# Routed experts written out tile by tile, 39 tiles, target rows carried in the loaded tile

**Profile.** How to read it: one execution, slowest core, us unless ns; L and a number is a source line. 1 busy time by engine, 2 the same in 40 slices (tenths; PEclk the granted TensorE clock), 3 DMA queues, 4 the chain that set the end, 5 groups by cost and what they waited for, 6 DMA issues and landing times.

```text
span 635.4 us, 14575 instructions
## 1 busy us (share of the span) xinstructions
PE 547.9 (86%) x3636; PEld 340.0 (54%) x3637; DVE 401.2 (63%) x1150; ACT 344.1 (54%) x1010; POOL 368.1 (58%) x741
## 2 busy tenths in 40 slices
PE   0199999769938999925999999999999999999974
PEld 0166777536624555512565565656656656556531
DVE  6127888747312333314488888888888888888842
ACT  0136888522203544414577677677676776776620
POOL 4205767625762444424166776777767767777543
PEclk9998999769977999965699999999999999999985
DMA  8912225400113222100000000000000000000000
GB/s 186 150 49 69 69 69 158 114 1 33 56 50 52 66 66 66 58 22 22 5 10 18 10 17 12 13 17 8 17 17 8 17 17 8 17 12 5 10 8 8
DMA packets 45037, 25.56 MB, mean 40 GB/s; under 512 B 14895, under 2 KB 42321, under 8 KB 45010
## 3 DMA queue, kind: packets, MB, share of 16 engines
q1 hardware_dynamic: 35090, 19.62, 12.4%
q0 software_dynamic: 2304, 4.74, 2.3%
q10 hardware_dynamic: 7616, 0.88, 1.3%
HBM read 15.74 MB, written 10.10 MB: 41 GB/s over the span
## 4 chain that ended last, share of the span: by engine, by line
PE 51%; DVE 1%; ACT 1%; POOL 1%; issue 1%; DMA 0%; POOLq 0%; DVEq 0%
PE bank L1084 11%; PE bank L1038 11%; PE bank L1029 7%; PE bank L1049 7%; PE bank L1025 3%; PE bank L1058 2%; PE bank L1093 2%; PE bank L1072 1%; PE bank L1016 1%; PE bank L1067 1%; PE bank L1076 1%; PE bank L1012 1%; DVE picked L1263 1%; ACT SC L1119 1%; PE bank L1089 1%; PE bank L1063 1%
## 5 line engine op out<-in xcount | busy, mean ns | idle before, releaser
L1127 ACT ACTIVATE PRT<-bank 77x512 f32<-77x512 f32 x128 | 74.8, 584 | 24.0 <-PE bank L1038 22.1
L1038 PE MATMUL bank<-cst,SC 128*77 128x128 f32 x512 | 83.4, 287 | 0.7 <-ACT SC L1119 0.7
L1084 PE MATMUL bank<-w,xn3T 128*128 128x512 f32 x128 | 75.8, 676 | 2.4 <-DVE picked L1263 2.0
L1038 PEld LDWEIGHTS bank<-cst,SC 128*77 128x77 f32 x512 | 61.3, 154 | 16.2 <-issue 14.8
L1119 ACT ACTIVATE SC<-SC,low 128x77 f32<-128x77 f32 x256 | 67.4, 346 | 2.9 <-DVE low L1209 2.8
L743 POOL DMA_INDIRECT routed<-ys,to x40 | 38.3, 957 | 51.4 <-DVE ys L939 51.4
L1195 DVE TENSOR_TENSOR SC<-bank,biasQ 128x616 f32<-128x616 f32 x64 | 51.1, 798 | 18.1 <-PE bank L1029 17.1
L1049 PE MATMUL bank<-PRT,VP 77*32 77x128 f32 x1024 | 55.4, 289 | 0.0
L1263 DVE TENSOR_TENSOR picked<-bank,OH 128x512 f32<-128x512 f32 x64 | 44.3, 692 | 15.2 <-PE bank L1084 11.8
L1029 PE MATMUL bank<-KB,QT 32*128 32x308 f32 x256 | 53.2, 493 | 0.0
L1202 DVE TENSOR_REDUCE top<-SC 128x8 f32<-128x616 f32 x64 | 50.5, 788 | 1.1
(11 more groups left out here) (212 smaller groups left out, 1251.7 us busy)
## 6 DMA issues: line engine op xcount, KB each, us to landing
sorted_x<-blank SPq DMA_DIRECT2D x10, 258.0 KB, 4.4
xs<-sorted_x SPq DMA_DIRECT2D x40, 64.0 KB, 1.9
X<-in_x SPq DMA_DIRECT2D x4, 512.0 KB, 7.3
wgu<-in_wgu SPq DMA_DIRECT2D x16, 128.0 KB
y<-routed SPq DMA_DIRECT2D x32, 64.0 KB, 1.8
out<-res SPq DMA_DIRECT2D x32, 64.0 KB, 1.6
ctxT<-in_ctxT SPq DMA_DIRECT2D x16, 77.0 KB, 1.9
mask<-in_mask SPq DMA_DIRECT2D x16, 77.0 KB, 2.0
```

Source lines behind the costliest of these rows:

```text
L1038: last = nc.tensor.transpose(bP[c % 2][0:SK, j * 128:j * 128 + 128], SC[u][:, c * HG + j, :], ident)
L1084: nc.tensor.matmul(bF[:, :], xn3T[u][:, :], w2[:, k * HT:(k + 1) * HT, :], start=True, stop=True).then_inc(s["f"], 1)
L1127: nc.scalar.activation(PT[c % 2][:, :], bP[c % 2][0:SK, :], ACT.Copy if c * HG < HH else ACT.Exp).then_inc(s["pTs"], 1)
```

**Old kernel.**

- time, median of 3 runs: 635.67 us (631.46 to 645.11)
- the profiled execution's own time: 637.23 us
- its span: 635.4 us, mean granted clock of TensorE 0.924
- busy over the whole span: PE 547.9, DVE 401.2, POOL 368.1, ACT 344.1 us
- 200 to 260 us (inside the loop over tiles): PE busy: 18.69, 18.63, 19.10 us of each 20, clock 1.00
- the same, POOL: 9.67, 9.49, 9.85 us of each 20

**Computes.**

```python
logits = x_ @ router.T
idx = jnp.argmax(logits, axis=-1)
onehot = jax.nn.one_hot(idx, router.shape[0], dtype=x.dtype)
u = jnp.einsum('bc,ehc->ebh', x_, up)
g = jnp.einsum('bc,ehc->ebh', x_, gate)
h = jax.nn.silu(g) * u
ye = jnp.einsum('ebh,ech->ebc', h, down)
y = jnp.einsum('ebc,be->bc', ye, onehot)
ys = jax.nn.silu(x_ @ w_gate_s.T) * (x_ @ w_up_s.T) @ w_down_s.T
return (y + ys).reshape(b, t, c)
# around it:
x = x + jnp.tanh(g_ffn[0]) * _L0_ffn_ref(_layernorm(x, axis=-1), ...)
```

**Modification.** The loop is replaced by code for 39 tiles, one after the other, with constant semaphore values. A tile is loaded with its 129th column, into one of four buffers, and VectorE casts that column tile by tile; the fetch of all target rows ahead of the loop is gone, and a buffer is loaded again only after that cast. TensorE's order within a tile's slot is now: up product of tile t, transpose of tile t+2, down product of tile t-2, transposes of the hidden rows of tile t-1. The word with the experts holds four tiles and is loaded every fourth tile, just before the transpose. The banks of PSUM are dealt out otherwise, and the wait for the shared expert's last addition moves to the first two down products.

```diff
-NTILE = 40
+NTILE = B * S // 128 + E - 1
+PER_WORD = 4
+WORDS = -(-NTILE // PER_WORD)
...
-    xs = [sb(f"xs{u}", [128, D]) for u in two]
-    targets = sb("targets", [128, NTILE])
+    xs = [sb(f"xs{w}", [128, D + 1]) for w in range(WAYS)]
-    bX, bH, bHT, bY = bank[0:2], bank[2:4], bank[4:6], bank[6:8]
+    bX, bH, bHT, bY = bank[6:8], bank[0:2], bank[2:4], bank[4:6]
...
         @block.sync
-            def load(t, u):
-                wait(sp, e["xT"], t - 1)
-                sp.dma_start(xs[u][:, :], rows(sorted_x, t, slice(0, D))).then_inc(l_x[u], 16)
-            pipeline(sp, NTILE, [(load, 0)])
+            for t in range(NTILE):
+                wait(sp, e["xT"], t - WAYS + 1)
+                wait(sp, e["to"], t - WAYS + 1)
+                sp.dma_start(xs[t % WAYS][:, :], sorted_x[128 * t:128 * t + 128, :]).then_inc(l_x[t % WAYS], 16)
...
         @block.gpsimd
-            pool.wait_ge(s_to, 1)
             for t in range(NTILE):
+                pool.wait_ge(e["to"], t + 1)
                 pool.wait_ge(e["ys"], t + 1)
...
         @block.tensor
-            def lookup(i):
-                now[0] = nc.tensor.value_load(turn_experts[0:1, bass.ds(i, 1)], min_val=0, max_val=E ** (2 * TILES) - 1)
-            def expert(place):
-                return ((now[0] >> (3 * place)) & (E - 1)).with_bounds(min_val=0, max_val=E - 1)
+            def lookup(t):
+                i, place = divmod(t, PER_WORD)
+                if place == 0:
+                    words[i] = nc.tensor.value_load(tile_experts[0:1, i:i + 1], min_val=0, max_val=E ** PER_WORD - 1)
+                w = words[i]
+                of = (w >> (3 * place)) if place else w
+                experts[t] = (of & (E - 1)).with_bounds(min_val=0, max_val=E - 1)
...
-            pipeline(pe, NTILE, [
-                (rows_T, 0), (down_e, DOWN), (hidden_T, 3), (up, UP)], TILES, begin=lookup)
+            for t in range(-2, NTILE + 2):
+                if 0 <= t < NTILE:
+                    up(t)
+                if 0 <= t + 2 < NTILE:
+                    lookup(t + 2)
+                    rows_T(t + 2)
+                if 0 <= t - 2 < NTILE:
+                    down_e(t - 2)
+                if 0 <= t - 1 < NTILE:
+                    hidden_T(t - 1)
...
         @block.scalar
-            act.wait_ge(s_scat, 16 * B)
-            with nc.allow_non_contiguous_dma(reason="one number of each row"):
-                act.dma_start(targets[:, :], sorted_x.rearrange("(t p) d -> p t d", p=128)[:, :, D]).then_inc(l_targets, 16)
-            pipeline(act, NTILE, [(rows_T, 0), (hidden_T, 3), (silu, 1)])
+            for t in range(-2, NTILE + 1):
+                if 0 <= t < NTILE:
+                    silu(t)
+                if 0 <= t + 2 < NTILE:
+                    rows_T(t + 2)
+                if 0 <= t - 1 < NTILE:
+                    hidden_T(t - 1)
...
         @block.vector
-            dve.wait_ge(l_targets, 16)
-            nc.vector.tensor_copy(to[:, :], targets[:, :]).then_inc(s_to, 1)
+            def place(t):
+                dve.wait_ge(l_x[t % WAYS], 16 * (t // WAYS + 1))
+                nc.vector.tensor_copy(to[:, t:t + 1], xs[t % WAYS][:, D:D + 1]).then_inc(e["to"], 1)
-            pipeline(dve, NTILE, [(result, 2), (product_e, 0)], WAYS)
+            for t in range(NTILE + 2):
+                if t < NTILE:
+                    product_e(t)
+                    place(t)
+                if t >= 2:
+                    result(t - 2)
```

More of the change, by code:

```diff
@@ L27 @@
 B, S, D = 32, 128, 128
+SPARE = 512
 SK = 77
@@ L34 @@
 T = 8
-NTILE = 40
[L36 to L40, removed]
+NTILE = B * S // 128 + E - 1
+SLOTS = -(-NTILE * 128 // SPARE) * SPARE
+PER_WORD = 4
+WORDS = -(-NTILE // PER_WORD)
 PAIR = 2
@@ L215, in build @@
         slot = sb("slot", [128, B], U32)
-        turn_experts = sb("turn_experts", [1, TURNS], I32)
+        tile_experts = sb("tile_experts", [1, WORDS], I32)
         s_w = sem("s_w")
@@ L677, in feed_forward_0 @@
     rankrow, segments, tilestart = (m[k] for k in ("rankrow", "segments", "tilestart"))
-    slot, turn_experts, sorted_x, routed = (m[k] for k in ("slot", "turn_experts", "sorted_x", "routed"))
+    slot, tile_experts, sorted_x, routed = (m[k] for k in ("slot", "tile_experts", "sorted_x", "routed"))
     wgs, wus, wds, wgu, wdn = (m[k] for k in ("wgs", "wus", "wds", "wgu", "wdn"))
@@ L690, in feed_forward_0 @@
     past = sb("past", [1, NTILE, E])
-    tef = sb("tef", [1, DOWN + NTILE + 2 * TILES])
-    packed = sb("packed", [1, TURNS])
+    tef = sb("tef", [1, WORDS, PER_WORD])
+    packed = sb("packed", [1, WORDS])
     two, WAYS = range(2), 4
@@ L709, in feed_forward_0 @@
     s = sems("f", "hid silu hT down add")
-    l_x = [sem(f"e_x{u}") for u in two]
-    l_targets = sem("e_targets")
-    s_to = sem("e_to")
+    l_x = [sem(f"e_x{w}") for w in range(WAYS)]
     st_y = [sem(f"e_y{w}") for w in range(WAYS)]
-    e = sems("e", "xT xTs h silu hid hT hTs y ys")
+    e = sems("e", "xT xTs h silu hid hT hTs y to ys")
     NC = B * S // 512
@@ L717, in feed_forward_0 @@
     bRank, bCount = bank[6], bank[7]
-    bX, bH, bHT, bY = bank[0:2], bank[2:4], bank[4:6], bank[6:8]
-    rows = lambda t, i, k: t.rearrange("(t p) d -> t p d", p=128)[bass.ds(i, 1), :, k].rearrange("o p d -> (o p) d")
+    bX, bH, bHT, bY = bank[6:8], bank[0:2], bank[2:4], bank[4:6]
     with nc.Block() as block:
@@ L745, in _ @@
             for w in range(WAYS):
-                pool.wait_ge(st_y[w], 16 * NTILE // WAYS)
+                pool.wait_ge(st_y[w], 16 * len(range(w, NTILE, WAYS)))
         @block.tensor
@@ L777, in _, with rows_T @@
             down(NC - 1)
-            def rows_T(t, w):
-                u = w % 2
-                landed(pe, l_x, t, u)
+            def rows_T(t):
+                pe.wait_ge(l_x[t % WAYS], 16 * (t // WAYS + 1))
                 wait(pe, e["xTs"], t - 1)
-                nc.tensor.transpose(bX[u][:, 0:128], xs[u][:, :], ident).then_inc(e["xT"], 1)
-            now = [None]
-            def lookup(i):
-                now[0] = nc.tensor.value_load(turn_experts[0:1, bass.ds(i, 1)], min_val=0, max_val=E ** (2 * TILES) - 1)
@@ L790, in expert @@
-            def expert(place):
-                return ((now[0] >> (3 * place)) & (E - 1)).with_bounds(min_val=0, max_val=E - 1)
-            def up(t, w):
-                u = w % 2
+                nc.tensor.transpose(bX[t % 2][:, 0:128], xs[t % WAYS][:, 0:D], ident).then_inc(e["xT"], 1)
+            words, experts = {}, {}
+            def lookup(t):
[5 more added lines that the diff above has]
+                experts[t] = (of & (E - 1)).with_bounds(min_val=0, max_val=E - 1)
@@ L795, in up @@
+            def up(t):
                 pe.wait_ge(e["xTs"], t + 1)
                 wait(pe, e["hid"], t - 1)
[L797 to L801, removed]
+                nc.tensor.matmul(bH[t % 2][:, :], xsT[t % 2][:, :], wgu[:, bass.ds(experts[t], 1), :],
+                                 start=True, stop=True).then_inc(e["h"], 1)
@@ L802, in hidden_T, with down_e @@
+            def hidden_T(t):
                 pe.wait_ge(e["hid"], t + 1)
                 wait(pe, e["hTs"], t - 1)
-                if isinstance(t, int) and t < 2:
+                for k in range(HC):
+                    last = nc.tensor.transpose(bHT[t % 2][:, k * 128:k * 128 + 128], hid[t % 2][:, k * 128:k * 128 + 128], ident)
+                last.then_inc(e["hT"], 1)
+            def down_e(t):
+                pe.wait_ge(e["hTs"], t + 1)
+                wait(pe, e["ys"], t - 1)
+                if t < 2:
@@ L805, in hidden_T @@
                     pe.wait_ge(s["add"], NC)
                 for k in range(HC):
[L807 to L816, removed]
+                    last = nc.tensor.matmul(bY[t % 2][:, 0:D], hidT[t % 2][:, k, :],
+                                            wdn[:, bass.ds(experts[t], 1), k * D:(k + 1) * D],
@@ L832, in _, with rows_T, silu, hidden_T @@
                     nc.scalar.activation(sg[k][:, :], bank_of[k][0][:, :], ACT.Silu).then_inc(s["silu"], 1)
-            act.wait_ge(s_scat, 16 * B)
-            with nc.allow_non_contiguous_dma(reason="one number of each row"):
-                act.dma_start(targets[:, :], sorted_x.rearrange("(t p) d -> p t d", p=128)[:, :, D]).then_inc(l_targets, 16)
-            def rows_T(t, u):
+            def rows_T(t):
                 act.wait_ge(e["xT"], t + 1)
                 wait(act, e["h"], t - 1)
-                nc.scalar.activation(xsT[u][:, :], bX[u][:, 0:128], ACT.Copy).then_inc(e["xTs"], 1)
-            def silu(t, u):
+                nc.scalar.activation(xsT[t % 2][:, :], bX[t % 2][:, 0:128], ACT.Copy).then_inc(e["xTs"], 1)
+            def silu(t):
                 act.wait_ge(e["h"], t + 1)
                 wait(act, e["hid"], t - 1)
-                nc.scalar.activation(act_g[u][:, :], bH[u][:, 0:H], ACT.Silu).then_inc(e["silu"], 1)
-            def hidden_T(t, u):
```

(36 more changed lines are left out.)

**Forecast.** TensorE was taken to bound the loop over tiles; 38 slots of 1.75 us against 76.38 us save 9.9 us, plus 1 us at the start: 11 us, from 635.67 to 624.5 us, range 617 to 633 us.

**Effect.** Change in run time: -1.3%.

| | before | after |
|---|---|---|
| time, median of 20 runs each | 638.17 us (630.23 to 645.11) | 628.28 us (622.39 to 634.45) |
| ratio | | 0.9865, 95% interval 0.9838 to 0.9892: 8.6 us less (6.9 to 10.3) |
| the profiled execution's own time, its span | 637.23, 635.4 us | 626.99, 625.2 us |
| first load of a tile to first scatter | 189.15 to 200.19: 11.04 us | 186.59 to 197.15: 10.56 us |
| first to last scatter | 76.38 us, 39 steps of 1.958 us | 65.20 us, 38 steps of 1.716 us |

The account below looks back on a forecast made before the run.

Parts of the forecast that it names:

- The price of the loop's turn: TensorE's loop over tiles: branch, word load and registers cost about 0.9 us in four tiles, 0.22 us a tile.
- the tile left out: Between first and last scatter: 38 slots instead of 39 tiles of 1.96 us, counted within the 9.9 us less.
- nearly all its slack behind the cast: Tile load, 1.9 us to landing: has about two slots, 3.5 us, less silu and product; later landing delays TensorE's transpose.
- the slot of 1.75 us: TensorE's new time per tile, estimated from slots inside a turn: 38 make 66.5 us against 76.38 us.
- One microsecond was added for the start: Start of the tiles: 1 us gained without the fetch of all target rows and with two tiles' lag.
- the whole gain of the stretch to the end: Expert tiles: nothing of the next layer starts before the last scatter lands, so savings go straight to the end.
- The strongest way to the other side: Loads held by casts and straight-code fetching hold TensorE over 2.3 us a tile, about 649 us; slower by over 2%: 0.06.

**Why the prediction was right in the outcome, and what its sum missed.**

The forecast was 624.5 us, 11 us less than the 635.67 us known then, with a range of 617 to 633 us and most of the chance on a change within 2%. Measured: 628.28 us against 638.17 us, 9.9 us less by the medians and 8.6 us by the ratio 0.9865. The outcome lies inside the range. Of the 3.8 us by which it is above the 624.5 us, 2.5 us are the kernel before itself, which took 638.17 us in the median of 20 executions and not the 635.67 us of three. From the first load to the next layer's first addition, the stretch that the change acts on, the gain was 12.2 us in one pair of profiles and 10.7 us in another, about the 11 us of the sum, but partly from terms that the sum did not have.

- **The price of the loop's turn was the main cause.** The prediction read about 0.9 us from four successive up products, the tile across the turn taking 2.66 us against 1.74 and 1.79 us, and counted on some 8 us for the 38 slots. With only the loops written out, all else as before, the tile with the word load took 1.89 us, the others 1.67 to 1.69 us, and the first and last scatter stood 68.69 us apart instead of 76.38 us: 7.7 us of the 11.2 us that the whole change took off there. That run was 0.9904 of before (0.9859 to 0.9949), 6.1 us less, but 2.6 us by the medians; the distance of the scatters shows the mechanism better than its time does.
- **The new order was given no term, and brought some 6 us with what came along.** With the loops written out, the new order, four buffers, 39 tiles and the target rows fetched in one DMA as before, the scatters stood 61.10 us apart, 7.6 us less than with the loops written out alone. One slot of it, some 1.6 us, is the tile left out, for which the sum had 1.96 us; the other 6 us belong to the order, the lags, the four buffers and the placing of the word load together. These were not run apart, and the tile was not left out alone, so their shares are not shown.
- **The load was said to lose nearly all its slack behind the cast, at no cost in the sum. It lost all of it.** The transposes' weight loads waited 14.1 us on 28 tiles. With eight tile buffers instead of four, or with the target rows fetched in one DMA as before, the scatters came 61.4 and 61.1 us apart instead of 65.2 us (66.5 us in a second profile). Carrying the target rows in the tile thus costs 4 to 5 us between the scatters with four buffers; with the old order and lags in the changed kernel they stood 69.99 us apart.
- **That the slot of 1.75 us came out was in part luck.** The changed kernel measured 1.716 us in one profile and 1.751 us in the other, means over 38 steps. Its slots that wait for nothing are 1.64 us, 0.1 us less than was taken from inside a turn of the loop, and the late loads put about 0.1 us on again: the 6 us and the 4 to 5 us of the two points above largely cancel.
- **One microsecond was added for the start.** From the first load to the first scatter 11.04 us became 10.56 us in one pair of profiles and 10.78 us became 10.47 us in the other, a third to a half of it; another 0.55 and 0.99 us came off between the last scatter and the next layer's first addition. The fetch of all target rows, named as one reason, does not show: with it put back in the changed kernel the start was 10.48 us.
- **TensorE's clock in the next layer was missing.** The prediction sent the whole gain of the stretch to the end. The next layer starts at a granted clock of 0.50, and it took 352.24 us in the changed kernel's first profile against 347.67 us before, because the clock came back 34 us after the layer's first matmul instead of 23 us. The same changed code took 347.55 us in another execution, with the clock back after 23 us; so the changed code does not always lose these 4.6 us. With filling matmuls, whose results nobody reads, ahead of the layer and in its first waits, the clock was at 1.00 from its first matmul on and the layer took 342 us in both kernels.
- **What stays open.** The late return was seen in four of the six profiles of kernels with written-out tiles and no filling, and in neither of the two of the kernel before; eight profiles do not show that the odds differ. The mean granted clock of every timed execution says more. From it, as an estimate (twice what is missing to 1.00, times the span), an execution spent on average 100 us at 0.50 in the kernel before (63 executions) and 103 us in the changed one (26), with standard errors of 1.0 and 1.2 us; but 108 us with only the loops written out (12), 109 us with eight buffers (6) and 113 us with the one fetch put back (6), with standard errors of 2 to 3 us. So more time at half clock goes with some of these kernels, and not with chance alone; why, and where in the execution, was not found. For the changed kernel itself the 3 us are hardly clear of the noise. With the clock held at 1.00 in both, the change was worth 9.2 us by the medians, so one or two microseconds between the stretch and the time may be spread of the executions and nothing else.

The strongest way to the other side, TensorE held at 2.3 us a tile by late loads and by the fetching of straight code, did not come: the loads were late, but the mean slot was 1.72 us, and no slot waits for code in the even slots of 1.63 us of the kernel with eight buffers, which is as long a program.

**What to carry to other kernels.**

Read a loop's price from the tile that crosses its turn, not from the busy share: TensorE was busy 18.6 to 19.1 of each 20 us and still gave 0.2 us a tile when the loop was written out. When a small step is hung on a buffer's release, count the ring from that step to the next use of the buffer; here the ring was full with four buffers and free with eight. After a gap on TensorE look at the granted clock of the next stage before you carry a gain to the end: filling matmuls ahead of it and in TensorE's first waits there took the next layer from 347.5 or 352.2 us to 342 to 343.5 us, while those ahead of it alone gained nothing (351.55 us).

**What the runs showed of the hardware that was not expected.**

A TensorE that the profile shows busy without a gap stayed at half clock. For 20 us of the next layer, from 286.1 to 306.1 us in the changed kernel, PE was busy 20.00 of 20.00 us and the granted clock stayed at 0.50, that is 1.2 GHz:

```profile
286.10:306.10 20.00, 20.00 (x116) 11.49 (x117) 7.46 (x17) 9.89 (x29) 4.58 (x13) 0.50 0.02 5
306.10:311.10 5.00, 5.00 (x28) 3.15 (x28) 2.61 (x7) 3.23 (x9) 3.10 (x11) 0.56 0.05 13
```

What ran there are transposes, bias products in bfloat16, scores from 32 rows of the array, weighted sums into 32 of its columns and a few projections. Filling matmuls of 512 columns on the whole array ahead of the layer and in its first waits had the clock at 1.00 from the layer's first matmul on (9.33 busy of 10.00 us). Which property of the matmuls makes the difference was not tried.

The Trainium skill, "TensorE: Matmul & The Clock Gate", section "What's actually happening", says that throttled is the default state and that activity releases the throttle. The fall agrees: PE's last matmul ended at 261.25 us and the clock was at 0.50 from 263 us on. The return does not agree as it stands: in the 20 us above the profile shows PE busy throughout, and the throttle was not released.

A load of 64.5 KB whose rows of 129 numbers lie together in DRAM landed in the same 1.9 us as one of 64.0 KB that leaves the 129th out. And the fetch of single numbers, one of each row, beside the first loads cost the start nothing that shows (10.48 us with it, 10.56 and 10.47 us without, in the changed kernel).
